# Two heads on the two halves of TensorE's rows in float32r, 512-column banks, and the feed-forward products inside attention

**Profiler page.** One profiled execution on the slowest core, in us unless ns is written; L12 is line 12 of the kernel. 1 busy time (PEld: TensorE's weight loads), 2 busy tenths in 40 slices (PEclk: granted clock), 3 DMA queues, 4 the chain that ended last, 5 costly groups with the idle time before them and its releaser, 6 DMA issues. The chain is left out here.

```text
span 2582.1 us, 45077 instructions
## 1 busy us (share of the span) xinstructions
PE 2427.4 (94%) x13088; PEld 982.8 (38%) x13088; DVE 1676.8 (65%) x3382; ACT 1400.1 (54%) x2950; POOL 423.0 (16%) x836
## 2 busy tenths in 40 slices
PE   7995599999999999999999999999999899999999
PEld 4552133333333333333333333333333255656566
DVE  5775588888878888788888788888887011111111
ACT  4441066676766766666676676767767721111110
POOL 5550411010111101011110111101111140303000
PEclk9996599999999999999999999999999999999999
DMA  6999902240413405043140422404000121222210
GB/s 213 295 292 222 140 22 35 44 72 7 73 26 54 71 6 74 10 68 50 30 74 5 73 29 51 72 6 73 6 8 9 43 93 66 82 65 65 65 65 32
DMA packets 135325, 179.78 MB, mean 70 GB/s; under 512 B 14450, under 2 KB 115204, under 8 KB 133060
## 3 DMA queue, kind: packets, MB, share of 16 engines
q1 hardware_dynamic: 132356, 171.91, 31.0%
q0 software_dynamic: 1248, 4.28, 0.5%
q10 hardware_dynamic: 1504, 0.92, 0.1%
HBM read 108.77 MB, written 68.16 MB: 69 GB/s over the span
## 5 line engine op out<-in xcount | busy, mean ns | idle before, releaser
L710 ACT ACTIVATE pr<-sc 128x512 f32<-128x512 f32 (+3 forms) x2560 | 1175.2, 538 | 606.5 <-PE sc L750 602.5
L822 DVE CUSTOM_DVE_ANT_0 ring<-ring,mask 128x640 f32<-128x640 f32 (+7 forms) x1024 | 901.4, 908 | 143.9 <-PE ring L732 129.0
L732 PE MATMUL ring<-ks,qs 96*128 96x512 bf16 (+3 forms) x2752 | 722.9, 347 | 62.5 <-DVE mx L822 25.6
L750 PE MATMUL sc<-qs,ks 99*128 99x512 bf16 (+3 forms) x2560 | 735.2, 354 | 31.3 <-ACT pr L710 13.3
L766 PE MATMUL pv<-pr,vq 128*32 128x512 f32 (+3 forms) x5120 | 604.7, 545 | 14.0 <-POOL pr L683 14.0
L820 DVE TENSOR_REDUCE mx<-ring 128x1 f32<-128x896 f32 (+4 forms) x512 | 489.2, 956 | 122.5 <-PE ring L732 114.6
L683 POOL TENSOR_SCALAR_AFFINE_SELECT pr<-pr 128x256 f32<-128x256 f32 x512 | 209.0, 408 | 1525.2 <-ACT pr L710 1520.3
L750 PEld LDWEIGHTS sc<-qs,ks 99*128 99x128 bf16 x2560 | 212.6, 98 | 586.1 <-ACT pr L710 436.5
L732 PEld LDWEIGHTS ring<-ks,qs 96*128 96x128 bf16 x2752 | 224.4, 99 | 465.3 <-DVE mx L822 185.0
L1031 DVE TENSOR_TENSOR y<-ps_y,x_res 128x256 f32<-128x256 f32 x64 | 27.2, 425 | 440.7 <-PE ps_y L986 440.7
L948 ACT ACTIVATE g<-ps_h,b1c 128x512 f32<-128x512 f32 x128 | 88.0, 687 | 391.4 <-PE ps_h L965 391.4
(11 more groups left out here) (64 smaller groups left out, 857.3 us busy)
## 6 DMA issues: line engine op xcount, KB each, us to landing
qk_scr<-parts SPq DMA_DIRECT2D x64, 384.0 KB, 4.8
qs<-qk_scr SPq DMA_DIRECT2D x96, 256.0 KB, 8.8
ks<-qk_scr SPq DMA_DIRECT2D x96, 256.0 KB, 19.1
v_scr<-vp SPq DMA_DIRECT2D x64, 256.0 KB, 4.6
vq<-v_scr SPq DMA_DIRECT2D x16, 1024.0 KB, 25.5
x_in<-in_x SPq DMA_DIRECT2D x16, 512.0 KB, 4.9
xnT_scr<-xnT SPq DMA_DIRECT2D x16, 512.0 KB, 2.8
zn_scr<-zn SPq DMA_DIRECT2D x64, 128.0 KB, 1.8
```

Source lines behind the costliest of these rows:

```text
L710: nc.scalar.activation(pr[h // 2][s % 2][:, h % 2, q0:], sc[bank(u, s, h)][:, q0:], ACT.Exp).then_inc(exp_done, 1)
L732: ins = pe.matmul(pair[:, at + k1:at + k1 + w], qs[of][0:KROWS, h, t * P:(t + 1) * P], ks[of][0:KROWS, h, k0 + k1:k0 + k1 + w], start=True ...
L750: pe.matmul(sc[bank(u, s, h)][:, q0:], ks[u][:, h, j * P:(j + 1) * P], qs[u][:, h, c * CH + q0:(c + 1) * CH], start=True, stop=True).then_ ...
L822: ins = nc.vector.tensor_tensor_reduce(out=piece, in0=piece, in1=mask[:, MW - keys:MW], scale=1.0, scalar=NEG, op0=ALU.add, op1=ALU.max, a ...
```

**Old kernel.**

| | before |
|---|---|
| time, median of 3 | 2578.7 us (2576.9 to 2581.08) |
| profiled execution, span | 2582.1 us |
| PE busy | 2427.4 us (94%) |
| DVE busy | 1676.8 us (65%) |
| ACT busy | 1400.1 us (54%) |
| POOL busy | 423.0 us (16%) |
| DMA, share of 16 engines (largest queue) | 31.0% |

**Computes.**

```python
# x is (4, 2048, 256) float32; H = 16 heads of DH = 16; hidden 1024
xn = layernorm(x)
Q, K, V = xn @ WQ + bQ, xn @ WK + bK, xn @ WV + bV      # split into 16 heads
scores = Q K^T / 4, causal                              # per head, 2048 x 2048
Z = softmax(scores) @ V
attn = sum over heads of Z @ WO + 16 * bO               # WO is (16, 256)
h = xn @ W1.T + scale * (xn @ m1.T) + b1                # m1, m2: outer products of rows 1..16 of xn, by batch
ffn = gelu(h) @ W2.T + scale * (gelu(h) @ m2.T) + b2
out = x + attn + ffn
```

**Modification.**

- Q and K are stored as two float32r parts; a product has three terms (48 rows) where it had six (96). Two heads lie on partitions 0 to 63 and 64 to 127, and scores and maxima are 50-row and 48-row products on either half of the array's rows. The causal mask of the maxima is a bf16 product added in PSUM instead of an operand of VectorE.
- All banks have 512 columns: three for scores, three for maxima and transposes, one for V, one for the feed-forward stage. Exponentials have three buffers where they had two; Q and K have two where they had three. V is 17 columns wide where it was 32.
- There is no separate feed stage. A class `Order` builds one list of all jobs when the kernel is built, by a forecast of each engine's time; every engine goes through this list unrolled. Feed-forward products lie between the jobs of attention. Hidden products leave PSUM through a copy with bias, and one Gelu goes over all 4096 columns of a chunk. Heads are summed on GpSimd.

```diff
-VW = 32
-PARTS = 3
-TERMS = [(0, 0), (0, 1), (1, 0), (1, 1), (0, 2), (2, 0)]
+VW = DH + 1
+PARTS = 2
+TERMS = [(0, 0), (0, 1), (1, 0)]
+HALF = 64
...
-        parts = sb("parts", [P, 2, 4, PARTS, CH], BF16)
-        rest = sb("rest", [P, 4, CH])
+        parts = sb("parts", [P, 2, 4, PARTS, CH], F32R)
...
+class Order:
+    SIGNAL = 0.2
+    MASK = 0.41
+    MAX_PE = {"third": 0.34, "second": 0.6, "first": 0.28, "whole": 0.24}
+    MAX_DVE = {"third": 0.6, "second": 0.69, "first": 0.33, "whole": 0.6}
+    TURN_TRIP = 7.0
+    LOAD_TRIP = 18.0
+    GELU = 6.5
...
+    def choose(self, found):
+        ready = {kind for kind, at in found.items() if at <= self.pe + 0.03}
+        score, maximum = self.halves()
+        if self.last_half is not None and max(self.half) > self.pe + 0.05:
+            beside = [kind for kind, e in (("score", score), ("max", maximum)) if kind in ready and e == 1 - self.last_half]
+            if beside:
+                return beside[0] if len(beside) == 1 or self.act <= self.dve else beside[1]
+        for kind in ("turn", "z", "heads"):
+            if kind in ready:
+                return kind
+        if "feed" in ready and self.ahead() < 0.1:
+            return "feed"
+        if "score" in ready and "max" in ready and score != maximum:
+            return "score"
+        if "value" in ready:
+            return "value"
...
+    def half_array(self, e, at, cost):
+        start = max(at, self.half[e])
+        self.half[e] = start + cost
+        self.pe, self.last_half = start + 0.03, e
+        return start + cost + self.SIGNAL
+
+    def whole_array(self, at, cost):
+        self.half = [max(at, *self.half) + cost] * 2
+        self.pe, self.last_half = self.half[0] - 0.05, None
+        return self.half[0] + self.SIGNAL
...
-                    pe.matmul(sc[bank(u, s, h)][:, q0:], ks[u][:, h, j * P:(j + 1) * P], qs[u][:, h, c * CH + q0:(c + 1) * CH],
-                              start=True, stop=True).then_inc(sc_ready, 1)
+                    rows = slice(HALF * e, HALF * e + KMAX)
+                    pe.matmul(score_bank[k % SCORE_BANKS][:, q0:], ks[u][rows, p, j * P:(j + 1) * P], qs[u][rows, p, c * CH + q0:(c + 1) * CH],
+                              start=True, stop=True).then_inc(score_ready, 1)
...
+                def cover(to, tiles):
+                    return pe.matmul(to, const["ident16"][:], const["mask16"][:, 0:tiles], start=False, stop=True)
...
+                    if kind == "whole":
+                        rows = slice(HALF * e, HALF * e + KROWS)
+                        ins = pe.matmul(to[:], qs[n % 2][rows, p, (TT * c + i) * P:(TT * c + i + 1) * P], ks[n % 2][rows, p, TT * P * k:TT * P * (k + 1)],
+                                        start=True, stop=True)
...
+                def hidden(m, k, d):
...
+                    ins = pe.matmul(feed_bank[:], eff1[:, d, k * P:(k + 1) * P], xc[m % 2][:, d], start=d == 0, stop=d == KD - 1)
...
+                    nc.scalar.activation(g[:, k], feed_bank[:], ACT.Identity, bias=b1c[:, k:k + 1]).then_inc(feed_read, 1)
...
+                    nc.scalar.activation(g[:], g[:], ACT.Gelu).then_inc(gelu_done, 1)
...
+                for job in ORDER:
+                    if job[0] == "score":
+                        score(*job[1:])
+                    if job[0] == "max":
+                        maximum(*job[1:])
+                    if job[0] == "value":
+                        values(*job[1:])
...
-        own = OwnWeights(nc, ctx, lt_scr, xnT_scr)
-        attend(nc, const, qk_scr, v_scr, m_scr, zn_scr, group0, stored, zn_stored, own, (W1T, b1, W2T, b2, WO, bO), scale)
-        feed(nc, const, x, own, xnT_scr, zn_scr, zn_stored, out)
+        attend_and_feed(nc, const, x, qk_scr, v_scr, m_scr, xnT_scr, lt_scr, group0, stored, W1T, b1, W2T, b2, WO, bO, scale, out)
```

More of the change, by code:

```diff
@@ L17 @@
 BF16 = mybir.dt.bfloat16
+F32R = mybir.dt.float32r
 P = 128
@@ L300, in _ @@
                 dve_alone = Alone(dve, dve_tick)
+                for e in range(2):
+                    nc.vector.memset(group0[1][HALF * e + 32:HALF * (e + 1), :, :].bitcast(F32), 1.0).then_inc(const["rows_set"], 1)
                 def statistics(b, c):
@@ L385, with row_of @@
-MAXIMA = list(row_maxima())
-NM = len(MAXIMA)
 CUT = TT * (CB - 1)
 SETS = [(0, CUT), (CUT, KT)]
-def maximum_at(h, t):
-    t0, t1 = SETS[t >= CUT]
[L394 to L404, removed]
+OWN, SLOTS = CB - 1, CB
+HT = HID // P
+ZR = DH + 2
+SCORE_BANKS, TURN_BANKS, PROBS = 3, 3, 3
+LEAD, TURN_LAG = 8, 4
+def row_of(h, t):
+    t0, t1 = SETS[t >= CUT]
+    return (t1 - t0) * h + t - t0
@@ L427, in ring_jobs @@
[L427 to L446, removed]
@@ L449, in uses, with maxima @@
[L449 to L477, removed]
+def maxima(c):
+    for p in range(PAIRS):
+        yield "third", c, p, 0, 0
+        yield "second", c, p, 0, 0
+        if c == 0:
+            yield "first", c, p, 0, 2
+        if c > 1:
+            yield "first", c, p, 0, 1
+        for i in range(TT):
+            for k in range(c):
+                yield "whole", c, p, i, k
@@ new lines, with maxima_stream @@
+FIRST_SET = [job for c in range(CB - 1) for job in maxima(c)]
+SECOND_SET = list(maxima(CB - 1))
+def maxima_stream():
+    yield from (("max", 0, job) for job in FIRST_SET)
+    yield from (("negate", 0, 0), ("turn", 0, 0))
+    for n in range(QUADS):
+        first = [("max", n + 1, job) for job in FIRST_SET] if n + 1 < QUADS else []
+        second = [("max", n + 1, job) for job in SECOND_SET[:LEAD]] if n + 1 < QUADS else []
+        yield from (("max", n, job) for job in SECOND_SET[LEAD if n else 0:])
+        yield "negate", n, 1
+        yield from first[:TURN_LAG]
+        yield "turn", n, 1
+        yield from first[TURN_LAG:]
+        if n + 1 < QUADS:
+            yield "negate", n + 1, 0
+            yield from second[:TURN_LAG]
+            yield "turn", n + 1, 0
+            yield from second[TURN_LAG:]
@@ L480, in load_qk, with numbered, feed_use @@
+ORDER = Order().run()
+def numbered(*kinds):
+    return {job: k for k, job in enumerate(job for job in ORDER if job[0] in kinds)}
+SCORE = numbered("score")
+IN_TURN = numbered("max", "turn", "z")
+HEADS = [("sums", 0), ("heads", 0)]
+def feed_use(job):
+    return job if job[0] in ("sums", "heads") else job[:3]
+FEED = {use: k for k, use in enumerate(dict.fromkeys(feed_use(job) for job in ORDER if job[0] in ("hidden", "outputs", "sums", "heads")))}
 def load_qk(sp, qk_scr, n, buffers):
@@ L870, in feed, with attend_and_feed @@
-def feed(nc, const, x, own, xnT_scr, zn_scr, zn_stored, out):
+        rows = qk_scr[w].rearrange("s b (g p e d) t -> s (b g) e d p t", g=QB, p=PAIRS, d=DH)
+        for e in range(2):
+            for i, term in enumerate(TERMS):
+                at = HALF * e + DH * i
+                sp.dma_start(dst[at:at + DH, :, :].bitcast(F32), rows[term[w], n, e]).then_inc(loaded, 16)
+def attend_and_feed(nc, const, x, qk_scr, v_scr, m_scr, xnT_scr, lt_scr, group0, stored, W1T, b1, W2T, b2, WO, bO, scale, out):
@@ L875, in feed @@
+        vq = [sb(f"vq{u}", [P, KT, GH, VW]) for u in range(3)]
+        pr = [[sb(f"pr{h}{v}", [P, 2, CH]) for v in range(PROBS)] for h in range(PAIRS)]
+        zt = [sb(f"zt{v}", [P, CH]) for v in range(2)]
+        rl = sb("rl", [P, TT, GH])
+        zn = [sb(f"zn{v}", [P, TT, GH, DH]) for v in range(2)]
+        zpair = sb("zpair", [P, TT, 2, DH])
+        zchunk = sb("zchunk", [P, TT, DH])
+        zs = [sb(f"zs{v}", [P, KT, ZR]) for v in range(2)]
+        zT = sb("zT", [ZR, CH])
         eff1 = sb("eff1", [P, KD, HID])
@@ new lines, in attend_and_feed @@
+        outer = sb("outer", [P, KD, D])
+        xc = [sb(f"xc{u}", [P, KD, CH]) for u in range(2)]
+        g = sb("g", [P, HT, CH])
+        y = sb("y", [P, CB, TT, D])
+        score_bank = [bank(f"score_bank{k}") for k in range(SCORE_BANKS)]
+        turn_bank = [bank(f"turn_bank{k}") for k in range(TURN_BANKS)]
+        pv = bank("pv")
+        feed_bank = bank("feed_bank")
+        qk_loaded = [qk_loaded0, sem("qk_loaded1")]
+        v_loaded = [sem(f"v_loaded{u}") for u in range(3)]
+        xc_loaded = [sem(f"xc_loaded{u}") for u in range(2)]
@@ L902, in feed, with projected @@
+        DIAG = 2 * TT * CB
+        SETUP = 4
+        def projected(eng):
+            for per_chunk, sems in zip((1, 1, 4, QB), stored):
+                for u in range(2):
+                    eng.wait_ge(sems[u], 16 * per_chunk * NCH // 2)
         with nc.Block() as block:
@@ new lines, in load_xc, with load_x @@
+                def load_xc(m):
+                    if m >= 2:
+                        sp.wait_ge(feed_ready, FEED["hidden", m - 2, HT - 1] + 1)
+                    sp.dma_start(xc[m % 2][:], xnT_scr[m]).then_inc(xc_loaded[m % 2], 16)
+                def load_x(m):
+                    b, c = m // CB, m % CB
+                    if b > 0:
+                        sp.wait_ge(out_stored[c], 16 * b)
```

(197 more changed lines are left out.)

949 lines of the change are left out of this document (439 added, 510 removed).

**Forecast.** TensorE was taken as the bound: about 1683 - 530 + 470 = 1620 us, with idle time 1790; projection 315 and filling plus last chunk 30 gave about 2135 us, 8 times in 10 between 2010 and 2320.

**Effect.** Run time went up by 12.4%.

The changed kernel takes 2899.2 us (median of 4 runs, 2888.2 to 2909.5) where the kernel before takes 2577.8 us: a ratio of 1.124, 95% interval 1.121 to 1.127. It is slower by 321 us, and 764 us above the forecast of 2135.

The account below looks back on a forecast made before the run.

Parts of the forecast that it names:

- a float32r column costs no more than a bf16 one, half of that goes: about 590 us: Attention's scores and maxima, about 1190 us of TensorE: products side by side on array halves save about 590 us.
- less 60 for masks and halves left alone: Attention on TensorE: some 60 us taken off the 590 us saving, for mask products and unpaired half-array products.
- 530 us of 1190: Attention on TensorE: net saving of 530 us from about 1190 us of scores and maxima.
- 1600 and 1410: VectorE and ScalarE in the merged groups: about 100 and 88 us per group of heads, respectively.
- the second limit: Merged groups: VectorE, at about 100 us a group, becomes a limit beside TensorE's 101 us.
- 315 for the stage: Projection stage: loses two rounding passes, but DMA is at 0.90 and bytes hardly change, so 315 us.
- 1790 us for the sixteen groups: Merged attention and feed work: TensorE's 1620 us plus 8 to 12% idle time, about 1790 us.
- the end: After the groups: filling and the last chunk add 30 us.
- 660 left: Scores, maxima and masks on TensorE: what remains of about 1190 us after the 530 us saving.
- 470 in the prediction: Feed-forward products merged into attention: some 470 us of TensorE, in place of a separate 512 us stage.
- some 170: TensorE idle time in the merged groups: 8 to 12%, as three engines coupled by three banks each interleave imperfectly.
- strongest way to slower: Merged groups: halves don't overlap, attention keeps 109 us a group, feed adds 29, wrong forecast adds waits: 2640 us; slower 0.05.

**Why the prediction was wrong.**

The prediction forecast 2135 us (2010 to 2320), with a chance of 0.94 for faster; the kernel took 2899.2 us against 2577.8.

**The main cause: float32r products on halves of the array leave TensorE at 1.2 GHz for 797 us instead of 160, and at the full clock they win next to nothing that could pay for it** (138.4 us a group of heads with its feed-forward products, against 107.8 + 32 before). With only the type set to bf16, halves kept, the kernel takes 2469 us; with only the halves undone (each product over all 128 rows), 2719 us. With both undone it takes 2477 us. At the full clock a group takes 135.7 us in bf16 over all rows; float32r adds 11 to 12, halves take off 9, in either combination. The low clock is 74 us in bf16 over all rows, 152 in float32r over all rows, 350 in bf16 halves and 797 in float32r halves.

**The step that failed first: "a float32r column costs no more than a bf16 one, half of that goes: about 590 us", less 60 for masks and halves left alone.** The column costs little more (over all rows 512 columns follow each other after 236 ns in float32r and 216 in bf16), and two halves do start together, within 4 ns of each other in 1414 of 1524 pairs. The net gain was to be 530 us of 1190, 45%. In the trace a score or maximum, its share of the mask products included, took 208 ns of TensorE's time at the full clock, against 213.6 before, counted from each start to the next: 3% less, or 5% without the stops. Three things had been left out:

- The load of weights that each product brings: 183 ns in float32r against 93 in bf16. In a row of pairs a float32r pair follows after 337 ns, a bf16 pair after 226. That two float32r halves give a factor of only 1.3 to 1.4 over one product on all rows (216 to 236 ns) is thus the type's doing; in bf16 the factor is 1.91. This alone doesn't explain the loss, since in bf16, too, halves gained only 9 us a group.
- At the full clock only three quarters of the products ran in a pair at all (1524 pairs and some 1050 that started more than 40 ns from any partner).
- Passages between halves and other products cost some 130 ns each (some 310 us over 2430 passages at the full clock, worked out as start to start less the time of the columns, which a float32 product takes twice). The kernel before had 1384 passages between scores or maxima and other products, mostly the products with V, at 96 ns each, 133 us in all. What halves add are the passages to and from feed-forward and mask products: 96 to 113 ns in the median, where bf16 over all rows has 3 ns. So the masks of the diagonal, 704 small products that before had been VectorE's work, took some 119 us at the full clock, twice the 60 that the prediction took for masks and lone halves together; without them a score or maximum took 186 ns.

The Trainium skill, page "TensorE: Matmul & The Clock Gate", section "Weight-path perf modes — Fast Weight Load (FWL) and DoubleRow", says that the fast weight load is on for 128 weights when the type isn't FP32. It doesn't say on which side float32r falls; the trace has 183 ns for it against 93 to 98 for bf16, which fits float32r counted as FP32, but no run here shows whether the fast load was on. The same page of the Trainium skill, section "The mechanism", says that products on distinct row groups run at once; the trace agrees, with starts 4 ns apart. The section "Measured speedup vs the span model" of that page of the Trainium skill has a speed-up of 3.07 for four tiles of 32 rows; the 1.3 to 1.4 in float32r and 1.91 in bf16 measured here are for two halves, and no run here has four.

**The step that failed second: the clock.** The prediction carried the clock of the attention stage before, 0.99 in the mean, over to the changed kernel without saying so. In the changed kernel the mean from 330 to 2860 us is 0.87. Groups of nearly equal work took 142 us with 7 us of low clock and 181 us with 75. Half of the added low-clock time, 318 us, is about the whole difference to the kernel before (321). Two things bring the clock down. One is stops: 14 of 30 falls come in or right behind a stop of TensorE of 3 to 6 us, ten of these a wait for K of the next group that the list had forecast too early; with that forecast put from 18 to 32 us the kernel took 2725 us, of which 523 us at the low clock. The other is the kind of product: 16 falls come without a stop ahead of them, ten of these in the first half of a group; and with the same list, about the same stops (2.1 to 4.3 us), but all 128 rows at work in each product, the low clock was 152 us (74 in bf16). The stops then cost far less: behind them the clock stayed low for 3 to 14 us each time, with halves for 20 to 51 us but once. That a half-row product keeps the clock up less well than a whole-row one is what these runs fit; which property of the work the chip looks at they do not show.

**What held.** TensorE stayed the bound: busy 2459 of 2530 us. The feed stage vanished as a stage, its products came in with their full cost and more. VectorE and ScalarE were busy 1460 and 1421 of 2530 us, near the 1600 and 1410 that the prediction had added up, but VectorE didn't become the second limit that it named. Projection took about what it did: scores start at 309 us, before at 299, where the prediction had 315 for the stage.

**The account.** The prediction put 1790 us for the sixteen groups. At the full clock they take 16 x 138.4 = 2214 us, 424 more; the 693 us at 1.2 GHz add 347. Projection was 6 us shorter than forecast and the end 14, and the median run is 13 us longer than the profiled one: 764 us in all. Of the 424 us some 430 are scores, maxima and masks, about 1090 us at the full clock where the prediction had 660 left (an estimate: the mean from start to start of each kind, times its count). The rest nearly cancels: feed-forward products took 532 us by the same count, against 452 before and 470 in the prediction, while TensorE idled for 71 of 2530 us where the prediction had some 170.

**The forecast's own "strongest way to slower"** named the right first mechanism ("a float32r product waits for its weights") and a list with a wrong forecast, and ended at 2640 us. Its 109 + 29 = 138 us a group is what was measured at the full clock, though not by its reason, as the halves do overlap; the waits are there too, and what it lacks is a term for the clock. The prediction's chance of 0.05 for slower was too little, since nothing in the rows of before showed two products on halves, or a float32r one.

**What stays open.** bf16 shortens both the transfers of Q and K and the products; putting the first maxima of a group later prices the waits for K at 175 us, but that list differs in other places too. That float32r lowers the clock is shown in two layouts, but not whether by its weight loads, by the time between products or, with halves, by the stops for K that only float32r has. Whether a list made for the true costs would let halves gain more wasn't tried.

**What to carry to other kernels.**

A product on half of the array's rows still brings a weight load of its own, and in float32r that load was twice as long as in bf16 (183 against 93 ns): put the distance from one pair's start to the next in the sum, weights included, and not the time of the columns. Count, too, how often the list changes between halves and other products: about 100 ns each time here. Where TensorE is the bound, forecast its clock as well: a change that halves the rows at work per product, or that leaves stops of a few us, can pay its gain back at 1.2 GHz; look at the granted clock before any other line. With two bf16 parts in place of float32r, which hold Q and K less finely, the same list took 4% off the kernel before.

**What the runs showed of the hardware that was not expected.**

- Pairs of products on two halves: both start within 4 ns, nine times in ten. The next pair of 512 columns comes after 337 ns in float32r and 226 ns in bf16. Over all rows one product follows another after 236 ns in float32r and 216 in bf16.
- A weight load of 128 columns takes 183 to 188 ns in float32r and 93 to 98 in bf16 at the full clock, for 50 rows as for 99 or 128.
- A passage to or from a product with V (four column groups) costs 94 to 98 ns in the kernel before and in bf16 over all rows as well. One between a score or maximum and a feed-forward or mask product costs 94 to 113 ns in the median with halves and 3 ns in bf16 over all rows.
- Time at 1.2 GHz with one and the same list of jobs: 797 us (float32r halves), 350 (bf16 halves), 152 (float32r, all rows), 74 (bf16, all rows). 16 of the 30 falls of the first came with no stop of TensorE ahead of them.
- After a stop of 3 to 6 us the changed kernel ran for 20 to 51 us at 1.2 GHz, but for one time of 7; the attention stage before was back after 10 us each time, and float32r over all rows after 3 to 14.
